# Gated cross-attention and a 16-expert mixture: last token group computed densely, head values held stationary in four column groups, two shorter lists

## The chip, the cores and the metric

The kernel runs on one NeuronCore of a Trainium2 chip. The metric is device microseconds of one execution, as the median of several runs. TensorE (PE) does matmuls and transposes, VectorE (DVE), ScalarE (ACT) and GpSimd (POOL) do the rest, SyncE (SP) issues most DMAs. A profile names instructions by engine and by line of the kernel (L1227 is line 1227).

## The reference, cut to what matters

16 sequences of 256 tokens (4096 rows of 256 numbers) attend, with 16 heads of 16 columns, to 16 contexts of 77 rows. Then each row goes through two shared experts and the best 4 of 16 routed experts (hidden width 128).

```python
scores = jnp.einsum('bhtd,bhsd->bhts', q, k) * scale + attn_mask[None, None, :, :]
scores = jnp.where(pad, -jnp.inf, scores)
probs = jax.nn.softmax(scores, axis=-1)
out = jnp.einsum('bhts,bhsd->bhtd', probs, v)          # then Wo, bo
x = x + jnp.tanh(g_xattn[0]) * attention(_layernorm(x), ctx)
...
up_s = jnp.einsum('th,seh->tse', xt, shared_up)
shared = jnp.einsum('tse,she->th', jax.nn.gelu(up_s, approximate=False), shared_down)
probs = jax.nn.softmax(xt @ router_w.T, axis=-1)
topk_p, topk_i = jax.lax.top_k(probs, TOP_K)
gate = jnp.zeros_like(probs).at[jnp.arange(n)[:, None], topk_i].add(topk_p)
up_r = jnp.einsum('th,reh->tre', xt, routed_up)
act = jax.nn.gelu(up_r, approximate=False) * gate[:, :, None]
routed = jnp.einsum('tre,rhe->th', act, routed_down)
x = x + jnp.tanh(g_ffn[0]) * (shared + routed)
```

The input `fside_SxS2_0` (the attention mask that is added) is not zero, the padding mask is empty, and everything is in float32.

## The kernel before, in words

The 4096 rows are eight groups of 512 rows: four tiles of 128 rows, or two halves of 256 rows (one sequence each). For each group `n` the steps are: LN1 and its transposes (XT), queries (Q), scores (S), the row maximum (MAX), exponentials (EXP), transposes of the exponentials (PT), head outputs (PV), the transpose of those (OT), the output projection (O), LN2, the transpose of its rows (X2), the router (R, GATE, RK, IDX), the shared experts (U, W).

Scores: a matmul uses 32 rows of TensorE (two heads of a block-diagonal `k_blk`), and `scores` issues the matmuls of `ROW_GROUPS` groups of rows in turn, each into a PSUM bank of its own. `exps` (L747) runs one ACT instruction per head, 8 per half tile, 512 in all. `head_outputs` takes per tile ten matmuls: the transposed exponentials are stationary (128 columns), and `v_blk` moves, 136 columns wide: 128 of values in block form and 8 of ones that give the sums. `take_heads` (L928, L930) inverts the sums and multiplies.

Routed experts: after the router, GpSimd writes each row four times into lists in DRAM, one per expert, by indirect DMAs (SCAT, L1190: 16 for a group). Groups 0 to 4 fill list set 0, groups 5 to 7 list set 1 (`SEGS`). When the last group of a set has been written, DVE works out a table of blocks (TABLE), SP writes pads behind the lists (PADS, L611, 16 DMAs) and loads the table, and the blocks of 128 rows are worked through in pairs: 48 pairs for set 0, 32 for set 1. A pair `q` is: two loads on SP (RIN, L638) into a ring of `XG` = 10, TURN (four transposes, L1402), STAGE (DVE copies the expert's weights), UP (L1227), gelu (L793), DOWN (L1428), the scaled rows into one of `YR` buffers by ACT or DVE in turn, and two indirect DMAs on GpSimd to the rows' places in `ys` (SPREAD, L1200). Pairs of set 0 run between the attention steps of groups 5 to 7. At the end each of the 32 tiles is fetched (FETCH, L653, 640 KB), added up on DVE (SUM, L1127 to L1131) and stored (STORE, L659); `CR` fetched tiles are in flight at once.

The order on each engine is written out: `DUE` holds for every step a number, and an engine's steps run in the order of these numbers. PSUM has eight banks, handed out from the same numbers. An engine takes its steps strictly in that order, SP too.

Of the kernel before, what the change touches and what calls it, by code (L numbers as in the profile page):

```python
# [1525 lines left out]
```

## Time and profile before

| | |
|---|---|
| time, median of 3 runs | 646.08 us (645.59 to 648.07) |
| time of the profiled execution | 645.03 us |
| its span, first to last instruction | 643.2 us |
| PE busy | 530.0 us (82%) |
| ACT busy, DVE busy | 393.2 us, 392.6 us (61% each) |
| POOL busy | 312.7 us (49%) |
| DMA | 106.62 MB, mean 166 GB/s |

The profiled execution's time is 1.83 us longer than its span, and 1.05 us below the median. Busy times are shares of the whole span; the kernel goes through stages with different limits, so they are to be read by stage.

### The profile page before, as it was taken

What the parts mean: (1) busy time and instruction counts of PE and PEld (TensorE: products, weight loads), DVE (VectorE), ACT (ScalarE), POOL (GpSimd) and SP (SyncE); (2) the same over time, 40 slices, a digit from 0 to 9 for tenths busy, and PEclk for the clock granted to TensorE, in tenths of its full rate; (3) what the DMA queues carried; (4) which work ended last, traced back from release to release, by engine and by line L of the source; (5) the groups of instructions that cost most, each with busy time, mean ns of one, the idle gap of its engine ahead of it and who ended that gap; (6) DMA issues with size and microseconds to landing.
All of it is one profiled execution on the core that took longest, in us unless ns stands there. A gap on an engine that the chain in (4) does not pass through costs nothing.

```text
span 643.2 us, 12044 instructions
## 1 busy us (share of the span) xinstructions
PE 530.0 (82%) x3576; PEld 442.7 (69%) x3576; DVE 392.6 (61%) x1275; ACT 393.2 (61%) x1009; POOL 312.7 (49%) x319
## 2 busy tenths in 40 slices
PE   4999998999999999996989988999893499988000
PEld 3567967878687777886879778888772478877000
DVE  3658678668969597856633364654471165667554
ACT  2486879877969688785955568987551155544000
POOL 2001027127073550720787775577777477777300
PEclk9899999899999997996989999999898599989555
DMA  6348314206133250676555655445549799897885
GB/s 205 93 94 328 68 37 155 55 27 185 12 128 88 62 153 9 81 195 191 146 179 160 189 161 152 141 125 170 175 77 192 238 332 322 301 349 286 291 280 197
DMA packets 91719, 106.62 MB, mean 166 GB/s; under 512 B 43124, under 2 KB 77434, under 8 KB 90984
## 3 DMA queue, kind: packets, MB, share of 16 engines
q1 hardware_dynamic: 77832, 72.13, 40.3%
q0 software_dynamic: 13824, 33.72, 15.0%
q8 instruction: 30, 0.49, 0.3%
q14 instruction: 33, 0.27, 0.2%
HBM read 61.03 MB, written 53.28 MB: 178 GB/s over the span
## 4 chain that ended last, share of the span: by engine, by line
PE 32%; POOL 21%; DMA 13%; SPq 12%; DVE 10%; issue 10%; ACT 2%; DVEq 0%; POOLq 0%; ACTq 0%
PE bank L1227 23%; POOL ys L1200 16%; POOL xs L1190 4%; DMA soft<-ys 4%; SPq L611 4%; PE bank L1303 3%; SPq L572 3%; SPq L583 3%; DMA out_rows<-xn 2%; DMA x_in<-in_x 2%; PE bank L1291 2%; PE bank L1428 2%; DMA tab_row<-tab_d 1%; PE bank L1402 1%; DVE soft L911 1%
## 5 line engine op out<-in xcount | busy, mean ns | idle before, releaser
L1200 POOL DMA_INDIRECT ys<-y_sb,early x160 | 162.6, 1016 | 63.5 <-issue 45.5
L1190 POOL DMA_INDIRECT xs<-xrow,slot x128 | 127.5, 996 | 102.8 <-DVE slot L1032 66.5
L747 ACT ACTIVATE soft<-soft,nmx 128x77 f32<-128x77 f32 x512 | 133.8, 352 | 17.9 <-DVE nmx L920 17.8
L1227 PE MATMUL bank<-x_t,w_up 128*128 128x128 f32 x640 | 87.7, 292 | 4.1 <-issue 4.1
L1227 PEld LDWEIGHTS bank<-x_t,w_up 128*128 128x128 f32 x640 | 84.5, 206 | 8.8 <-issue 7.2
L1428 PE MATMUL bank<-w_ffn,hid 128*128 x320 | 82.7, 393 | 4.9 <-ACT hid L793 3.2
L1227 PE MATMUL bank<-v_blk,soft 128*128 128x136 f32 x640 | 84.4, 289 | 1.3 <-ACT soft L754 1.2
L1227 PEld LDWEIGHTS bank<-v_blk,soft 128*128 128x128 f32 x640 | 81.1, 198 | 4.7 <-issue 3.1
L1109 DVE COPY w_up<-w_ffn 128x256 f32 x160 | 41.5, 306 | 68.3 <-PE bank L1227 40.4
L1182 POOL TENSOR_TENSOR rstd<-ve,neg_half 128x2 f32<-128x2 f32 (+1 forms) x24 | 20.0, 833 | 122.5 <-DVE ve L878 122.2
L1428 PEld LDWEIGHTS bank<-w_ffn,hid 128*128 128x128 f32 x320 | 56.6, 193 | 17.0 <-issue 11.5
L1402 PE MATMUL bank<-ident,early 128*128 128x128 f32 x320 | 45.8, 281 | 25.9 <-DMA early<-xs 25.9
L788 ACT ACTIVATE x_t<-bank 128x512 f32<-128x512 f32 x80 | 45.0, 598 | 32.1 <-PE bank L1402 31.4
L793 ACT ACTIVATE hid<-bank 128x256 f32<-128x256 f32 x80 | 30.3, 384 | 50.3 <-PE bank L1227 48.0
L1402 PEld LDWEIGHTS bank<-ident,early 128*128 128x128 f32 x320 | 38.5, 146 | 30.0 <-issue 27.8
L911 DVE SCALAR_TENSOR_TENSOR soft<-bank,am_b 128x308 f32<-128x308 f32 x128 | 53.5, 469 | 8.7 <-PE bank L1291 8.5
L1119 DVE TENSOR_SCALAR y_sb<-bank,early 128x256 f32<-128x256 f32 x80 | 34.9, 477 | 33.6 <-PE bank L1428 25.1
L754 ACT ACTIVATE soft<-bank 128x512 f32<-128x512 f32 (+1 forms) x96 | 45.9, 523 | 14.5 <-PE bank L1303 14.3
L801 ACT ACTIVATE y_sb<-bank,early 128x256 f32<-128x256 f32 x80 | 33.5, 470 | 25.6 <-PE bank L1428 22.2
L920 DVE TENSOR_REDUCE nmx<-soft 128x8 f32<-128x616 f32 x64 | 48.5, 784 | 0.3
L1303 PE MATMUL bank<-ident,soft 128*128 128x128 f32 x320 | 47.1, 282 | 1.7 <-DVE soft L911 0.8
L1303 PEld LDWEIGHTS bank<-ident,soft 128*128 128x128 f32 x320 | 37.8, 145 | 8.7 <-issue 5.2
(108 smaller groups left out, 753.9 us busy)
## 6 DMA issues: line engine op xcount, KB each, us to landing
early<-xs SPq DMA_DIRECT2D x160, 129.0 KB, 2.5
...
out_rows<-xn SPq DMA_DIRECT2D x32, 128.0 KB, 4.7
ys<-y_sb,early POOLq DMA_INDIRECT x160, 3.9
```

Of the source, the lines that this page charges most:

```text
L747: last = nc.scalar.activation(s, s, ACT.Exp, bias=nmx[:, r, HPC * c + h:HPC * c + h + 1])
L754: nc.scalar.activation(p_t[:, t % 2, 4 * i:4 * i + k, :].rearrange("p k n -> p (k n)"), bank(u)[:, 0:k * P], ACT.Copy).then_inc(bank_free[ ...
L788: nc.scalar.activation(x_t[:, q % 2, :], bank(u)[:, :], ACT.Copy).then_inc(bank_free[BANK[u]], 1)
L911: nc.vector.scalar_tensor_tensor(out=scr[:, (TILES * n + t) % RS, c, o:o + QW].rearrange("p (h s) -> p h s", h=QH), in0=bank(u)[:, 0:QW].r ...
L920: nc.vector.tensor_reduce(nmx[:, r, HPC * c:HPC * c + HPC], scr[:, r, c, 0:HALF].rearrange("p (h s) -> p h s", h=HPC), X, ALU.max, negate= ...
L1109: last = nc.vector.tensor_copy(w_up[:, q % 2, b, :], w_ffn[:, bass.ds(e, 1), 0:2 * P].rearrange("p a n -> p (a n)"))
L1190: nc.gpsimd.indirect_dma_start(xs[s][:, :], bass.IndirectOffsetOnAxis(ap=slot[:, n % 2, t, k:k + 1], axis=0), xrow[:, n % 2, t, k, :], Non ...
L1200: nc.gpsimd.indirect_dma_start(ys[s][:, :], bass.IndirectOffsetOnAxis(ap=xg[:, q % XG, b, E:E + 1].bitcast(U32), axis=0), y_sb[:, q % YR, ...
L1227: mm = nc.tensor.matmul(dst, lhs, rhs, start=k == 0, stop=k == len(pairs) - 1)
L1303: mm = nc.tensor.transpose(bank(u)[:, (k - 4 * i) * P:(k - 4 * i + 1) * P], scr[:, (TILES * n + t) % RS, k // HCH, (k % HCH) * P:(k % HCH ...
L1402: mm = nc.tensor.transpose(bank(u)[:, (C * b + c) * P:(C * b + c + 1) * P], xg[:, r, b, c * P:(c + 1) * P], ident[:, :])
L1428: mm = nc.tensor.matmul(bank(u)[:, b * E:(b + 1) * E], hid[:, q % 2, b * P:(b + 1) * P], w_ffn[:, bass.ds(e, 1), 2 * P:4 * P].rearrange("p ...
```

## The change

Four things change. (1) The last group (7) is no longer routed through lists: `SEGS` is ((0, 5), (5, 7)), so set 1 has 24 pairs, and group 7's 16 scatters, ranks, slots and row copies go. All 16 experts run on all 512 rows of group 7: per expert `all_up` (two matmuls of 512 columns), a gelu of 512 columns, `all_down` (four matmuls of 256 columns in two halves), and DVE adds each expert's output times a gate that is zero where the expert was not picked. SP stores these rows straight from `x_res`. (2) In the head outputs the values are stationary, 32 columns (two heads) at a time, in four column groups of TensorE, and the transposed exponentials of both tiles of a half move, 256 columns; the output is already transposed. The sums come from `accum_out` of the exponentials on ACT; DVE inverts them spread over 512 columns (RCP), TensorE transposes these (RD, in place of OT), ACT copies them back, DVE multiplies. (3) Scores use four row groups. (4) `YR` goes from 5 to 4, `CR` from 4 to 6, and the `DUE` numbers of all steps are new. In the new order of PE, when DOWN of pair 47 (the last of set 0) has been issued, there remain 22 TURN, 24 UP and 24 DOWN, one X2, the router and the shared experts of group 7, and all 16 dense experts; behind the last DOWN stand 9 dense ups and 20 of the 32 dense downs.

```diff
-ROW_GROUPS = 2
+ROW_GROUPS = 4
...
-VW = P + HPC
+CG, CH = P // 32, 2
...
-SEGS = ((0, 5), (5, 8))
+SEGS = ((0, 5), (5, 7))
+ROUTED = SEGS[-1][1]
...
-XG, YR, CR = 10, 5, 4
+XG, YR, CR = 10, 4, 6
...
-        v_blk = sb("v_blk", [P, 2, C, HCH, VW])
-        soft = sb("soft", [P, 2 * NCH * P + RS * C * HSP])
+        v_blk = sb("v_blk", [P, 2, C, CG, CH, 2 * D])
+        soft = sb("soft", [P, TILES * NCH * P + RS * C * HSP])
...
-                    wait_full(sp, ("PV", ((b - 2) // BPG, 2 * (b % BPG) + 1)))
+                    wait_full(sp, ("PV", ((b - 2) // BPG, b % BPG)))
...
+            def store_out(j):
+                for t in (2 * j, 2 * j + 1):
+                    wait_free(sp, ("DW", (N_ROUTED - 1, j)))
+                    sp.dma_start(out_v[(G - 1) * TILES + t], x_res[:, (G - 1) % 2, t, :]).then_inc(out_stored, 16)
...
-                        for c in range(C):
-                            sp.dma_start(v_blk[:, r, c, :, P:VW], ones_c).then_inc(ones_in, 16)
...
             def exps(n, t, c):
                 act.wait_ge(max_done, 2 * (TILES * n + t) + c + 1)
+                if n:
+                    act.wait_ge(rden_done, BPG * (n - 1) + t // 2 + 1)
...
-                    last = nc.scalar.activation(s, s, ACT.Exp, bias=nmx[:, r, HPC * c + h:HPC * c + h + 1])
+                    hh = HPC * c + h
+                    last = nc.scalar.activation(s, s, ACT.Exp, bias=nmx[:, r, hh:hh + 1],
+                                                accum_out=p_sum[:, t, hh:hh + 1])
...
-            def take_ot(n, j):
+            def take_sums(n, j):
+                u = ("RD", (n, j))
                 wait_full(act, u)
+                nc.scalar.activation(r_den[:, :], bank(u)[:, :], ACT.Copy).then_inc(bank_free[BANK[u]], 1)
...
+            def gelu_all(e):
+                u = ("DU", (e,))
+                wait_full(act, u)
+                nc.scalar.activation(hid_s[:, e % 2, :], bank(u)[:, :], ACT.Gelu).then_inc(bank_free[BANK[u]], 1)
...
+            def invert_sums(n, j):
+                dve.wait_ge(exp_done, 2 * (TILES * n + 2 * j + 2))
+                sums = p_sum[:, 2 * j:2 * j + 2, :].rearrange("p t h -> p (t h)")
+                nc.vector.reciprocal(r_den[:, :].rearrange("p (k d) -> p k d", d=D), bc_last(sums, D)).then_inc(rden_done, 1)
+
+            def take_heads(n, j):
+                u = ("PV", (n, j))
+                if n:
+                    wait_full(dve, ("O", (n - 1, j)))
                 wait_full(dve, u)
...
+                wait_free(dve, ("RD", (n, j)))
+                nc.vector.tensor_tensor(o_t[:, :, T * j:T * j + T], bank(u)[:, :].rearrange("p (c n) -> p c n", c=C),
+                                        r_den[:, :].rearrange("p (c n) -> p c n", c=C), ALU.mult)\
+                    .then_inc(bank_free[BANK[u]], 1)
...
+            def gated_out(e, j):
+                u = ("DW", (e, j))
+                if e == 0:
+                    dve.wait_ge(gated, 2)
+                wait_free(dve, ("DW", (e - 1, j)) if e else ("W", (G - 1, j)))
+                wait_full(dve, u)
+                for t in (2 * j, 2 * j + 1):
+                    rows = x_res[:, (G - 1) % 2, t, :]
+                    last = nc.vector.scalar_tensor_tensor(out=rows, in0=bank(u)[:, (t % 2) * E:(t % 2 + 1) * E],
+                                                          scalar=r_gate[:, t, e:e + 1], in1=rows,
+                                                          op0=ALU.mult, op1=ALU.add)
+                last.then_inc(bank_free[BANK[u]], 1)
...
+            def head_outputs(n, j):
+                u, b = ("PV", (n, j)), BPG * n + j
+                pe.wait_ge(vblk_loaded[b % 2], 16 * len(V_PIECES) * (b // 2 + 1))
+                refill(u)
+                for t in (2 * j, 2 * j + 1):
+                    for i in range(3):
+                        wait_free(pe, ("PT", (n, t, i)))
                 for c in range(C):
-                    mm = whole(bank(u)[:, c * VW:(c + 1) * VW], [(p_t[:, t % 2, HCH * c + k, :], v_blk[:, b % 2, c, k, :])
-                                                                 for k in range(HCH)])
+                    for k in range(CH):
+                        for g in range(CG):
+                            mm = nc.tensor.matmul(bank(u)[32 * g:32 * g + 32, c * T:(c + 1) * T],
+                                                  v_blk[:, b % 2, c, g, k, :], p_t[:, 2 * j:2 * j + 2, HCH * c + g + k, :],
+                                                  start=k == 0, stop=k == CH - 1)
                 mm.then_inc(bank_full[BANK[u]], 1)
...
+            def all_up(e):
+                u = ("DU", (e,))
+                if e == 0:
+                    pe.wait_ge(wr_in, 16)
+                refill(u)
+                whole(bank(u)[:, :], [(w_ffn[:, N_SHARED + e, c * P:(c + 1) * P], x2_t[:, c, :]) for c in range(C)])\
+                    .then_inc(bank_full[BANK[u]], 1)
+
+            def all_down(e, j):
+                u = ("DW", (e, j))
+                refill(u)
+                wait_free(pe, ("DU", (e,)))
+                for t in (2 * j, 2 * j + 1):
+                    mm = nc.tensor.matmul(bank(u)[:, (t % 2) * E:(t % 2 + 1) * E], hid_s[:, e % 2, t * P:(t + 1) * P],
+                                          w_ffn[:, N_SHARED + e, 2 * P:4 * P], start=True, stop=True)
                 mm.then_inc(bank_full[BANK[u]], 1)
```

## Rows read from the trace of the kernel before

**Rows 1.** The page's busy times: engine, us (share of span), instructions.
```profile
span 643.2 us, 12044 instructions
PE 530.0 (82%) x3576; PEld 442.7 (69%) x3576; DVE 392.6 (61%) x1275; ACT 393.2 (61%) x1009; POOL 312.7 (49%) x319
```

**Rows 2.** Windows by stage: length, busy us (count) per engine, PEclk, DMA share, GB/s.
```profile
50.00:250.00 200.00, 190.16 (x1372) 155.23 (x1371) 156.28 (x542) 158.93 (x454) 75.50 (x79) 0.98 0.34 102
...
306.30:508.30 202.00, 172.56 (x1149) 150.15 (x1147) 96.11 (x338) 123.68 (x276) 148.81 (x149) 0.94 0.56 160
508.30:602.00 93.70, 78.07 (x508) 69.43 (x508) 55.12 (x146) 42.65 (x96) 66.82 (x64) 0.92 0.91 314
602.00:643.20 41.20, 0.00 (x0) 0.00 (x0) 21.64 (x43) 0.00 (x0) 0.00 (x0) 0.50 0.74 242
```

**Rows 3.** The page's chain that ended last, shares of the span by engine.
```profile
PE 32%; POOL 21%; DMA 13%; SPq 12%; DVE 10%; issue 10%; ACT 2%; DVEq 0%; POOLq 0%; ACTq 0%
```

**Rows 4.** Timeline of POOL at stage ends: start, us, instruction, [idle before].
```profile
306.33 1.13 POOL L1190 DMA_INDIRECT xs<-xrow,slot  x1 [27.79 <-DVE slot L1032]
...
506.00 0.98 POOL L1200 DMA_INDIRECT ys<-y_sb,early  x1 [0.41 <-DVE y_sb L1119]
507.28 0.98 POOL L1200 DMA_INDIRECT ys<-y_sb,early  x1 [0.30 <-issue]
515.36 0.98 POOL L1200 DMA_INDIRECT ys<-y_sb,early  x1 [7.10 <-ACT y_sb L801]
...
600.62 1.38 POOL L1200 DMA_INDIRECT ys<-y_sb,early  x1 [0.30 <-issue]
```

**Rows 5.** Timeline of SP and PE between list set 0 and list set 1.
```profile
478.63 14.40 SPq L611 DMA_DIRECT2D xs<-in_pad  x16
...
506.88 1.08 PE L1402 MATMUL bank<-ident,early 128*128 128x128 f32 x4 [17.80 <-DMA early<-xs]
```

**Rows 6.** Groups by line and shape: busy us, mean ns of one | idle before.
```profile
L747 ACT ACTIVATE soft<-soft,nmx 128x77 f32<-128x77 f32 x512 | 133.8, 352 | 17.9 <-DVE nmx L920 17.8
...
L1227 PE MATMUL bank<-v_blk,soft 128*128 128x136 f32 x640 | 84.4, 289 | 1.3 <-ACT soft L754 1.2
...
L1291 PE MATMUL bank<-k_blk,q_t 32*128 32x154 f32 x512 | 35.2, 315 | 5.0 <-DVE soft L911 3.5 <-DVE early L853 1.1 <-DVE x_res L940 0.4
...
L1227 PE MATMUL bank<-x_t,w_ffn 128*128 128x512 f32 x64 | 30.1, 596 | 0.0
L1227 PE MATMUL bank<-w_ffn,hid_s 128*128 128x256 f32 x128 | 30.1, 382 | 0.8 <-ACT hid_s L783 0.8
...
L1127 DVE TENSOR_TENSOR soft<-soft 128x512 f32<-128x512 f32 x32 | 22.0, 688 | 27.9 <-DMA soft<-ys 27.7
...
L928 DVE RECIPROCAL rden<-bank 128x16 f32<-128x16 f32 x32 | 8.1, 253 | 17.6 <-PE bank L1227 17.5
...
L815 ACT ACTIVATE g_tan<-g_raw 128x2 f32<-128x2 f32 x1 | 0.2, 194 | 0.0
```

**Rows 7.** Windows: exponentials (first two rows), head outputs, scores alone.
```profile
50.00:250.00 200.00, 87.89 (x317) 0.98 0.34 102
306.30:508.30 202.00, 29.02 (x84) 0.94 0.56 160
...
50.00:250.00 200.00, 54.56 (x400) 52.09 (x400) 0.00 (x0) 0.98 0.34 102
...
50.00:250.00 200.00, 22.30 (x328) 16.60 (x328) 0.98 0.34 102
```

**Rows 8.** Timelines: one run of 8 exponentials, one of 16 score matmuls.
```profile
231.32 2.09 ACT L747 ACTIVATE soft<-soft,nmx 128x77 f32<-128x77 f32 x8
...
225.46 0.82 PE L1291 MATMUL bank<-k_blk,q_t 32*128 32x154 f32 x16
```

**Rows 9.** The page's DMA issues: KB each, median us to landing.
```profile
out_rows<-xn SPq DMA_DIRECT2D x32, 128.0 KB, 4.7
ys<-y_sb,early POOLq DMA_INDIRECT x160, 3.9
```

More of the change, by code:

```diff
@@ L93 @@
     "PE": {
[37 rows of a table removed]
-        "TURN": (27964, 28008, 28346, 28390, 29023, 29067, 29701, 29745, 30666, 30710, 31565, 31609, 32071, 32115,
[11 rows of a table removed]
-        "DOWN": (28479, 28744, 29327, 29422, 30197, 30292, 30571, 30926, 31205, 31470, 31881, 31976, 32387, 32526,
[5 rows of a table removed]
[41 rows of a table added]
+        "TURN": (27693, 27737, 28338, 28382, 29142, 29186, 29822, 29910, 30780, 30824, 31194, 31965, 32274, 32678,
[9 rows of a table added]
+        "DOWN": (28598, 28863, 29448, 29543, 30406, 30501, 30912, 31007, 31282, 31775, 31870, 32491, 32766, 33045,
[4 rows of a table added]
     },
     "ACT": {
-        "K": (864, 1004, 3901, 3961, 4508, 4678,),
@@ new lines @@
+        "X2": (5462, 7547, 9961, 11779, 13919, 15687, 17882, 19600, 22209, 23300, 27069, 27283, 30086, 36274, 43666,
+            46804,),
+        "REXP": (8097, 12256, 16164, 20077, 23777, 27710, 36598, 47170,),
+        "U": (8167, 8482, 12276, 12942, 16184, 16850, 20097, 20763, 24834, 25209, 27730, 28704, 38249, 38493, 47536,
+            47687,),
+        "DU": (49208, 50058, 51285, 51458, 53029, 53882, 54511, 54779, 55300, 55473, 55994, 56167, 56688, 56861,
+            57382, 57555,),
+        "TURN": (27918, 27968, 28604, 28654, 29444, 29494, 30438, 30488, 30852, 30902, 31266, 32087, 32346, 32750,
[9 rows of a table added]
@@ new lines @@
+        "RCP": (3616, 6020, 8105, 9824, 11367, 13747, 15263, 17562, 19144, 21544, 23153, 25298, 26867, 30238, 38949,
+            41343,),
+        "PV": (4497, 6642, 8729, 10404, 12614, 14288, 16522, 18208, 20435, 22073, 24215, 25592, 28068, 34924, 39766,
+            44316,),
+        "O": (4903, 6988, 9064, 10713, 13067, 14636, 17008, 18517, 20757, 22382, 24640, 25979, 29103, 35233, 40075,
+            44951,),
+        "LN2": (4987, 7072, 9220, 10986, 13151, 14753, 17092, 18634, 21095, 22538, 25178, 26135, 29243, 35317, 40231,
+            45035,),
@@ new lines @@
+        "LN2B": (5224, 7309, 9680, 11301, 13681, 15323, 17622, 19282, 21721, 22853, 26801, 26927, 29775, 35927,
+            43473, 45387,),
+        "R": (7882, 12045, 16011, 19892, 23657, 27621, 36540, 47112,),
+        "GATE": (8165, 12284, 16192, 20105, 23885, 27738, 36789, 47423,),
+        "IDX": (8804, 12807, 16748, 20835, 24380, 29425, 37505,),
+        "W": (9142, 9340, 13370, 13543, 17267, 17484, 21215, 21365, 26255, 26333, 30098, 30389, 39165, 39581, 48202,
+            48280,),
+        "DW": (49788, 49950, 51077, 51177, 51881, 51981, 52081, 52725, 53258, 53522, 54251, 54351, 54866, 54966,
+            55066, 55166, 55560, 55660, 55760, 55860, 56270, 56370, 56470, 56570, 56980, 57080, 57180, 57280, 57690,
+            57790, 57890, 57990,),
@@ new lines @@
+        "TABLE": (24718, 37827,),
+        "STAGE": (26993, 27264, 28143, 28211, 29181, 29363, 30036, 30176, 30716, 31300, 31368, 31667, 31803, 32302,
[4 rows of a table added]
+        "DOWN": (29013, 29685, 30624, 31210, 31898, 32614, 33305, 33787, 34239, 35437, 36276, 37181, 38287, 38618,
+            40375, 40884, 41728, 42102, 42516, 42934, 43539, 44028, 44690, 45515, 46011, 46565, 47333, 48513, 48947,
+            50243, 50708, 51553, 52354, 53168, 53977, 54606,),
+        "SUM": (46655, 46862, 47178, 47985, 48358, 48665, 49037, 49454, 49633, 50088, 50860, 51277, 51726, 52181,
+            52508, 52825, 53636, 54088, 54451, 54696, 55960, 56115, 56670, 56825, 57380, 57535, 58090, 58245,),
@@ new lines @@
+        "L_S": (3855,),
+        "W_IN": (3687, 4191,),
+        "KOUT": (1671, 4737, 7482,),
+        "VOUT": (2217, 2301, 3729, 3813, 5662, 6188, 6474, 7524,),
+        "KB": (1167, 1713, 2343, 4999, 7146, 8465, 9751, 10878, 14073, 15083, 17915, 18996, 21761, 23107, 26824,
+            29092,),
+        "VB": (2679, 3183, 4233, 6642, 8801, 10374, 12417, 14451, 16358, 18293, 20239, 22139, 23793, 26236, 28546,
+            34924,),
+        "X1": (9426, 13629, 17570, 21451, 28504, 30475, 39667,),
@@ new lines @@
+        "MASKIN": (0, 1125, 5593, 9604, 11940, 16019, 19900, 24297,),
+        "OUT": (57998, 58098,),
+        "TABLE1": (25186, 38295,),
+        "TABLE": (26740, 39511,),
+        "PADS": (25228, 38337,),
+        "RIN": (27160, 27429, 27530, 27631, 27732, 27832, 27933, 28034, 28135, 28404, 29548, 29787, 30639, 30893,
[4 rows of a table added]
+        "FETCH": (46212, 46254, 46296, 46338, 46380, 46422, 48283, 48460, 48502, 48770, 49770, 50131, 50508, 50651,
+            50857, 51315, 52495, 52950, 53086, 53317, 55173, 55215, 55257, 55299, 55341, 55383, 56770, 56815,),
@@ L292, in indices @@
         return pairs
+    if step == "DU":
+        return [(e,) for e in range(N_ROUTED)]
+    if step == "DW":
+        return list(product(range(N_ROUTED), range(BPG)))
     ranges = {
-        "K": (len(KW), C), "KOUT": (len(KW),), "V": (V_UNITS,), "VOUT": (V_UNITS,), "KB": (B,), "VB": (B,), "W_IN": (2,), "L_1": (1,),
+        "K": (len(KW), C), "KOUT": (len(KW),), "V": (V_UNITS,), "VOUT": (V_UNITS,), "KB": (B,), "VB": (B,), "W_IN": (2,),
         "L_S": (1,),
         "XT": (G, C), "Q": (G, C), "S": (G, TILES, QN), "MAX": (G, TILES, C), "EXP": (G, TILES, C),
-        "PT": (G, TILES, 3), "PV": (G, TILES), "SCAT": (G, TILES), "U": (G, N_SHARED),
+        "PT": (G, TILES, 3), "SCAT": (ROUTED, TILES), "U": (G, N_SHARED), "COPY": (ROUTED, BPG),
+        "RK": (ROUTED,), "IDX": (ROUTED,), "X1": (ROUTED,), "OUT": (BPG,),
         "TABLE": (len(SEGS),), "TABLE1": (len(SEGS),), "PADS": (len(SEGS),),
-        "FETCH": (G * TILES,), "SUM": (G * TILES,), "STORE": (G * TILES,)}
-    by_half = ("OT", "O", "LN2", "RT2", "LN2B", "COPY", "X2", "W")
+        "FETCH": (ROUTED * TILES,), "SUM": (ROUTED * TILES,), "STORE": (ROUTED * TILES,)}
+    by_half = ("PV", "RCP", "RD", "O", "LN2", "RT2", "LN2B", "X2", "W")
     return list(product(*[range(k) for k in ranges.get(step, (G, BPG) if step in by_half else (G,))]))
@@ L311 @@
     ORDER[_engine] = [(_step, _idx) for _, _, _step, _idx in sorted(_all)]
-TAKER = {"K": "ACT", "V": "DVE", "XT": "ACT", "Q": "ACT", "S": "DVE", "PT": "ACT", "PV": "DVE", "OT": "ACT", "O": "DVE",
-         "X2": "ACT", "R": "DVE", "RK": "DVE", "U": "ACT", "W": "DVE", "TURN": "ACT", "UP": "ACT"}
+TAKER = {"K": "ACT", "V": "DVE", "XT": "ACT", "Q": "ACT", "S": "DVE", "PT": "ACT", "PV": "DVE", "RD": "ACT", "O": "DVE",
+         "X2": "ACT", "R": "DVE", "RK": "DVE", "U": "ACT", "W": "DVE", "DU": "ACT", "DW": "DVE", "TURN": "ACT", "UP": "ACT"}
 def place_units():
@@ L347, in block_program @@
 def block_program(nc, x, ctxT, mask, attn_mask, g_x, g_f, wkvT, wqoT, bqk, bo, bv, wffn, wr, ident_c, tri_c, const_c,
-                  ones_c, pad, out):
+                  pad, out):
     with ExitStack() as es:
@@ L582, in value_blocks @@
                 for h8, s0, rows, k, p0 in V_PIECES:
-                    sp.dma_start(v_blk[p0:p0 + rows, r, :, k, D * h8:D * h8 + D],
+                    g, h = h8 // 2, h8 % 2
+                    sp.dma_start(v_blk[p0:p0 + rows, r, :, g, k - g, D * h:D * h + D],
                                  v_b[s0:s0 + rows, :, D * h8:D * h8 + D]).then_inc(vblk_loaded[r], 16)
@@ L675, in _ @@
             for step, idx in ORDER["SP"]:
-                if step == "L_1":
-                    for r in range(2):
-                        for c in range(C):
-                            sp.dma_start(v_blk[:, r, c, :, P:VW], ones_c).then_inc(ones_in, 16)
-                elif step == "L_S":
+                if step == "L_S":
                     sp.dma_start(w_rt[:, :], wr).then_inc(rt_in, 16)
@@ L713, in _ @@
                     store(*idx)
+                elif step == "OUT":
+                    store_out(*idx)
+            sp.wait_ge(out_stored, 16 * TILES)
             for r in range(CR):
-                sp.wait_ge(c_out[r], 16 * len(range(r, G * TILES, CR)))
+                sp.wait_ge(c_out[r], 16 * len(range(r, ROUTED * TILES, CR)))
         @block.scalar
@@ L829, in _ @@
                     take_u(*idx)
+                elif step == "DU":
+                    gelu_all(*idx)
                 elif step == "TURN":
@@ L995, in pick_experts @@
                     .then_inc(selected, 1)
+                if n >= ROUTED:
+                    dve.wait_ge(selected, n + 1)
+                    nc.vector.tensor_tensor(r_gate[:, :, :], r_prob[:, :, :], r_sel[:, :, :], ALU.mult).then_inc(gated, 1)
+                    dve.wait_ge(gated, 1)
+                    nc.vector.tensor_scalar(r_gate[:, :, :], r_gate[:, :, :], g_tan[:, 1:2], None, ALU.mult)\
+                        .then_inc(gated, 1)
+                    return
+                s = SEG_OF[n]
                 if n == 0:
@@ L1462, in _ @@
                     shared_down(*idx)
+                elif step == "DU":
+                    all_up(*idx)
+                elif step == "DW":
+                    all_down(*idx)
                 elif step == "RK":
@@ L1514 @@
         "const": const.astype(np.float32),
-        "ones": (head_of == np.arange(HPC)).astype(np.float32),
         "pad": np.tile(np.where(np.arange(ROW) == E, 2.0, 0.0).astype(np.float32), (P, 1)),
```

157 lines of the change are left out of this document (51 added, 106 removed), and 222 rows, old and new, of the table DUE.

## The prediction

> **What bounds the kernel now.** I read the busy times first: PE is busy for 82% of the span, no other engine for more than 61% [rows 1]. That average hides stages, so I cut the span where the work changes [rows 2, 4]: A, up to 306.3 us, attention of groups 0 to 4 and part of 5; B, to 508.3, the 48 pairs of set 0 between the attention of groups 5 to 7; C, to 602, the 32 pairs of set 1; D, to 643.2, fetch, sum, store. The chain that ended last gives PE 32% and POOL 21% [rows 3], and the windows say where each has its part:
>
> - A: PE is busy 190.2 of 200 us between 50 and 250, a share of 0.951; ACT has 0.795, DVE 0.78 [rows 2]. PE binds, ACT is not far behind.
> - B: POOL binds. It issues 144 indirect DMAs there (16 scatters for each of groups 5, 6, 7 and 96 spreads), at a pitch of 1.28 us (506.00 to 507.28) [rows 4]: 184 of 202 us. The reader is to see that POOL's busy share of 0.74 [rows 2] misses the fixed 0.30 us before each.
> - Between B and C: group 7's scatters come last, then 16 pads (14.4 us on SP), then the table; PE stands for 17.8 us [rows 5].
> - C: 32 pairs in 78.07 us of PE, 2.44 us each, with DMA at a share of 0.91 [rows 2].
> - D: PE has nothing; 12 tiles take 41.2 us from the last spread's end to the end, 3.4 us each [rows 2, 4].
>
> **The change, part by part.** *Head outputs.* Before, 40 instructions for a half took 54.56/10 = 5.46 us [rows 7]. Now there are 32 (two for each of 16 matmuls), 256 columns wide. Ordinary ones of that width cost 30.1/128 = 0.235 us [rows 6]; if the four column groups do not run at once, a half costs 7.5 us, and that is the upper bound. The nearest row for groups that do is the score run: 16 instructions of 154 columns in two row groups in 0.82 us [rows 8], 51 ns each, 85 ns for 256 columns; four groups at once would give half of that. So 1.4 to 2.7 us if they overlap; I take 2.0. Ten halves in A's 200 us: 34 us less PE. *Scores.* They take 22.3 us there [rows 7]; four row groups save between nothing (all four banks must be free) and half; I take 5.
>
> The Trainium skill ("TensorEngine Tiling (Array Packing)", Key Properties) says that changing the tiling mode drains TensorE, which speaks against more tiled runs. The score row shows what idle time stands before tiled runs now: 5.0 us in all, at 64 runs 0.08 us each, and all of it laid to DVE [rows 6]. With 32 more changes of mode that is 2.6 us of PE, where PE no longer binds; by the rule alone there is a cost without a figure.
>
> *Sums from ACT's accumulator.* No row shows one. An exponential lasts 352 ns [rows 6] and eight take 2.09 us [rows 8], a pitch of (2.09 - 0.352)/7 = 0.248 us, so neighbours overlap by 0.104. Lower bound: nothing. If a sum needs an instruction of its own, the nearest row is the shortest on ACT, two columns in 194 ns [rows 6]: 0.09 us with the overlap, 0.194 without, 0.298 if it also takes away the overlap of the exponential. I take 0.09, since all else on ACT overlaps. For VectorE, the skill ("VectorE: DVE Perf Modes", Two Vector instructions with no wait between them) counts an operation that writes out its accumulator as two instructions; no run here shows it for ACT.
>
> *So stage A:* PE falls to 190.2 - 34 - 5 = 151 of 200 us. ACT rises by 317 x 0.09 = 28.5 [rows 7] to 187.4, a share of 0.937, where PE stood at 0.951. One bound takes the place of the other: 0 us. The page just named first warns (PSUM Bottleneck) that a faster TensorE leaves the emptying of PSUM as the limit. By the PE rows alone A would lose up to 39 us; by that rule, nothing.
>
> *DVE* loses 32 small inversions (0.253 us [rows 6]) and 32 multiplications and gains 16 inversions and 16 multiplications of 512 columns. For the inversion the bounds are 0.69 us (another DVE operation with 512 columns [rows 6]) and 8.1 (all of the 253 ns scaling with its 16 columns); I take 0.69, with which DVE stays about level. At 8.1 DVE would bind A, at 44 us more. The copy of the inverted sums replaces that of the head outputs, size for size.
>
> *Stage B.* Group 7's 16 scatters go: 128 DMAs at 1.28 are 164 us. Of the 18 us in which POOL stood before I leave half: 173, so POOL ends set 0 at 479 instead of 508 (bounds 470 to 488). PE keeps up: 172.6, less three halves (9) and less group 7's router and shared experts (2 + 2 x 1.88 + 2 x 1.88, about 10), which move behind, is 154, a share of 0.89; ACT 123.7 + 84 x 0.09 = 131 [rows 2, 7]. Set 1 now ends with group 6, so its table and pads fall into B. There SP waits behind 14.4 us of pads [rows 5] with the loads of pair 35 next in its queue; PE's TURN waits for those, then POOL. The ring of 10 pairs, at 2.56 us of POOL a pair, covers 25.6 us. The hole of 17.8 us on PE goes.
>
> *Behind B.* PE has done pair 47 some 5 us before its spreads end, so at 474. It still has 24 pairs without two TURNs (24 x 2.44 - 1.1 = 57.5), group 7's 10, and the dense experts: 64 instructions of the shared-up kind and 128 of the shared-down kind, as many as the whole kernel ran of each, so 30.1 + 30.1 [rows 6]. Sum 127.7; at A's share of 0.951 that takes 134, to 608. The pairs were measured at a clock of 0.92; with PE busy throughout (0.98 between 50 and 250 [rows 2]) they lose some 3: 605. Then the last add on DVE (1 us) and a store that lands in 4.7 us [rows 9]: 611. Other engines: POOL has 48 spreads, 61 us. Set 1's tail, 8 tiles at 3.4 = 28 us, starts when the last DOWN is spread; behind it PE has 9 x 1.88 + 20 x 0.94 = 36 us, so the tail is covered. Four buffers for the spreads give 4 x 2.56 = 10 us against a landing of 3.9 [rows 9]: nothing.
>
> **Sum.** A 0, B 29 less; after B the same 135 us or slightly less (479 to 611), because stage D's waiting is filled with dense work. Span 611.5; with 1.83 outside the span and 1.05 to the median, **615 us**; its own range is 604 to 627 (POOL's holes at either bound, PE's share 0.93 to 0.97).
>
> **Rivals.**
>
> 1. *The accumulator makes ACT the bound* (the other side). ACT reaches PE's old share at (190.2 - 158.9)/317 = 0.099 us per sum. Each further 0.01 costs 428 sums outside B x 0.01/0.951 = 4.5 us, so the gain is gone at 0.16. At 0.194: 43 us more, 658; at 0.298: 705. For: ACT is in order and each sum follows its exponential. Against: its neighbours overlap today.
> 2. *Column groups run one after the other.* 7.5 us a half: PE in A's 200 us is 190.2 + 20.6 - 5 = 206, 16 us more time, 5 in the rest of A, and 7 in B, where PE's share passes 0.95. 643: faster by a hair, no change, or slower.
> 3. *In-order waits behind B.* 28 tiles (768 KB each) and 24 pairs (514 KB) are 34 MB, 108 us at C's 314 GB/s, under PE's 134. But DVE takes sums and dense adds in one order, and the sums waited 27.7 us for 32 fetches [rows 6]; 24 us of it would land on an engine that has about 100 of 134 us to do, and banks come free late: some 15 us, 630. SP's pads past the ring's cover are of this kind.
> 4. *A shrinks.* A sum that costs nothing leaves ACT at 0.795: up to 33 us, half of it 598.
>
> **Chances.** Forecast 0.56; rival 1 0.13 (with the slow inversion), 2 0.09, 3 0.14, 4 0.08. About 0.5% (3.2 us) is what a measurement of this kernel tells from no change. Faster by more: 0.56 + 0.08 + 0.13 + 0.03 of rival 2 = 0.80. Within: 0.01 + 0.03 + 0.02 = 0.06. Slower: 0.03 of rival 2 and 0.11 of rival 1 = 0.14. The range for 8 in 10 takes in rivals 3 and 2 and half of 4: 598 to 646.
>
> **What would show it.** In A, PE's share falls to about 0.75 and ACT's rises to about 0.94; eight exponentials with their sums take 2.7 to 2.9 us (3.6 in rival 1). A head-output run of 32 instructions lasts 2 us (7.5 in rival 2). POOL's last spread of set 0 ends near 479, with no hole before the next. PE is busy from there to some 6 us before the end, and DVE's waits for fetches stay off its path (rival 3 shows PE waiting for banks that DVE empties). I am wrong if ACT's pitch is over 0.35 us, if PE has holes after 480, or if A's end moves by more than 10 us.

## The result and the profile after

The changed kernel takes 650.15 us (median of 4 runs, 649.07 to 650.60) and the kernel before 645.84 beside it (645.59 to 648.07): a ratio of 1.0057, interval 1.0031 to 1.0083. It is slower by half a per cent, where 615 us and a gain were forecast, and 650.15 lies above the range. The page's span, busy times and chain that ended last, in the places of [rows 1, 3]:

```profile
span 648.7 us, 12371 instructions
PE 550.9 (85%) x3508; PEld 414.9 (64%) x3508; DVE 445.5 (69%) x1258; ACT 444.5 (69%) x1515; POOL 278.8 (43%) x287
...
PE 48%; ACT 17%; DVE 16%; issue 7%; POOL 6%; DMA 3%; another core or an unknown queue 2%; SPq 1%; DVEq 0%; ACTq 0%; POOLq 0%
```

POOL and the DMAs have nearly left the chain (POOL 21% to 6%, DMA 13% to 3%), which fits the forecast for B and the end; ACT and DVE have come in (2% to 17%, 10% to 16%), which fits no step of it. The windows by stage, cut where POOL's work cuts them, first the 200 us that [rows 2] begin with (length, busy us of PE, PEld, DVE, ACT, POOL, then PEclk, DMA share, GB/s):

```profile
50.00:250.00 200.00, 162.25 (x1081) 112.11 (x1080) 150.53 (x425) 165.18 (x653) 57.14 (x60) 0.81 0.28 82
...
353.40:529.50 176.10, 154.74 (x1085) 130.22 (x1084) 96.17 (x294) 126.05 (x339) 131.41 (x133) 0.97 0.63 176
529.50:642.30 112.80, 112.59 (x582) 87.87 (x580) 89.80 (x234) 42.92 (x87) 50.92 (x49) 1.00 0.75 269
642.30:648.70 6.40, 0.01 (x1) 0.00 (x0) 3.89 (x9) 0.00 (x0) 0.00 (x0) 0.73 0.37 123
```

The cuts come from POOL's timeline (start, us, instruction, idle time before it), as in [rows 4]:

```profile
353.43 1.13 POOL L1251 DMA_INDIRECT ys<-y_sb,early  x1 [32.59 <-ACT y_sb L820]
...
528.53 0.99 POOL L1251 DMA_INDIRECT ys<-y_sb,early  x1 [0.30 <-issue]
529.83 0.99 POOL L1251 DMA_INDIRECT ys<-y_sb,early  x1 [0.30 <-issue]
...
612.35 0.99 POOL L1251 DMA_INDIRECT ys<-y_sb,early  x1 [0.30 <-issue]
```

| stage | before, us | forecast | after | after less before |
|---|---|---|---|---|
| A, to the first DMA of POOL's long run | 306.3 | 306.3 | 353.4 | +47.1 |
| B, to the last spread of set 0 | 202.0 | 173 | 176.1 | -25.9 |
| behind B | 134.9 | 132.5 | 119.2 | -15.7 |

B and what follows gave 41.6 us where 31.4 were forecast: no hole between set 0 and set 1 (528.53 to 529.83), PE busy for 112.59 of 112.80 us, 6.4 us of tail. A took 47.1 away. From the last scatter of group 0 to that of group 4, POOL's timeline has 195.4 us (123.1 to 318.5), 48.85 us a group; before it was 163.9 (113.1 to 277.0), 40.98. So of the 47.1 us, 10.0 had come by group 0's last scatter, 31.5 in groups 1 to 4 and 5.6 behind them. What is new in A, by line and shape (busy us, mean ns of one, idle time before):

```profile
L761 ACT ACTIVATE soft<-soft,nmx 128x77 f32<-128x77 f32 x512 | 176.0, 350 | 7.0 <-DVE nmx L941 6.2 <-issue 0.4
...
L761 ACT ACTIVATION_READ_ACCUMULATOR soft<-soft,nmx 128x1 f32 x512 | 98.1, 192 | 0.7 <-issue 0.7
...
L949 DVE RECIPROCAL r_den<-p_sum 128x512 f32<-128x512 f32 x16 | 53.5, 3347 | 7.4 <-ACT soft L761 7.2
...
L1370 PE MATMUL bank<-soft,v_blk 128*32 128x256 f32 x512 | 39.1, 457 | 0.5 <-ACT soft L769 0.5
...
L1342 PE MATMUL bank<-k_blk,q_t 32*128 32x154 f32 x512 | 30.5, 346 | 7.0 <-DVE soft L932 4.3 <-ACT q_t L750 1.0 <-ACT soft L769 1.0
```

Two things stand out. Each sum is an instruction of its own on ACT; in the timeline the exponentials follow one another in 0.34 us (203.05, 203.41, 203.75) where it was 0.248 [rows 8]:

```profile
203.05 0.36 ACT L761 ACTIVATE soft<-soft,nmx 128x77 f32<-128x77 f32 x1
203.32 0.19 ACT L761 ACTIVATION_READ_ACCUMULATOR soft<-soft,nmx 128x1 f32 x1
203.41 0.34 ACT L761 ACTIVATE soft<-soft,nmx 128x77 f32<-128x77 f32 x1
203.66 0.18 ACT L761 ACTIVATION_READ_ACCUMULATOR soft<-soft,nmx 128x1 f32 x1
203.75 0.34 ACT L761 ACTIVATE soft<-soft,nmx 128x77 f32<-128x77 f32 x1
...
205.46 0.34 ACT L761 ACTIVATE soft<-soft,nmx 128x77 f32<-128x77 f32 x1
205.72 0.18 ACT L761 ACTIVATION_READ_ACCUMULATOR soft<-soft,nmx 128x1 f32 x1
```

And the inversion of 512 columns takes 3.35 us, not 0.69. DVE's and PE's timelines show where it stands:

```profile
110.10 3.35 DVE L949 RECIPROCAL r_den<-p_sum 128x512 f32<-128x512 f32 x1 [0.77 <-ACT soft L761]
113.37 1.43 DVE L941 TENSOR_REDUCE nmx<-soft 128x8 f32<-128x616 f32 x2
...
113.60 1.08 PE L1381 MATMUL bank<-ident,r_den 128*128 128x128 f32 x4 [2.60 <-DVE r_den L949]
114.61 3.64 PE L1370 MATMUL bank<-soft,v_blk 128*32 128x256 f32 x32
```

DVE starts it 0.12 us after the half's last exponential (which ends at 109.98); PE waits 2.60 us for it; DVE's next maxima wait behind it. PE's clock in A is 0.81 where it was 0.98. So three theories stood: the inversion, as a wait for PE or as a block on DVE; the sums on ACT; the clock.

### The profile page after: what moved, and what is told of

It is laid out like the page before. It is cut to its first block, busy times and chain, and to the rows that moved or that the text cites. A ratio compares the mean times of both kernels' runs of the same rounds, so it can differ in the third digit from the quotient of the medians.

```text
span 648.7 us, 12371 instructions
## 1 busy us (share of the span) xinstructions
PE 550.9 (85%) x3508; PEld 414.9 (64%) x3508; DVE 445.5 (69%) x1258; ACT 444.5 (69%) x1515; POOL 278.8 (43%) x287
## 4 chain that ended last, share of the span: by engine, by line
PE 48%; ACT 17%; DVE 16%; issue 7%; POOL 6%; DMA 3%; another core or an unknown queue 2%; SPq 1%; DVEq 0%; ACTq 0%; POOLq 0%
PE bank L1278 27%; ACT soft L761 9%; PE bank L1496 6%; DVE r_den L949 5%; POOL ys L1251 5%; PE bank L1448 4%; PE bank L1370 4%; PE bank L1470 2%; DVE soft L932 2%; PE bank L1316 2%; PE bank L1354 2%; ACT L761 1%; DMA x_in<-in_x 1%; DVE st L892 1%
## 5 line engine op out<-in xcount | busy, mean ns | idle before, releaser
L1251 POOL DMA_INDIRECT ys<-y_sb,early x144 | 146.5, 1017 | 100.5 <-ACT y_sb L820 45.8
L761 ACT ACTIVATE soft<-soft,nmx 128x77 f32<-128x77 f32 x512 | 176.0, 350 | 7.0 <-DVE nmx L941 6.2
L1241 POOL DMA_INDIRECT xs<-xrow,slot x112 | 110.6, 987 | 149.7 <-DVE slot L1066 117.7
L761 ACT ACTIVATION_READ_ACCUMULATOR soft<-soft,nmx 128x1 f32 x512 | 98.1, 192 | 0.7 <-issue 0.7
L1496 PE MATMUL bank<-w_ffn,hid 128*128 x288 | 74.6, 393 | 6.1 <-ACT hid L812 2.4
L1278 PEld LDWEIGHTS bank<-x_t,w_up 128*128 128x128 f32 x576 | 72.5, 194 | 6.7 <-issue 4.6
L1278 PE MATMUL bank<-x_t,w_up 128*128 128x128 f32 x576 | 75.1, 279 | 0.5 <-DVE w_up L1156 0.2
L1278 PE MATMUL bank<-x_t,w_ffn 128*128 128x512 f32 x128 | 68.2, 669 | 0.0
L1496 PEld LDWEIGHTS bank<-w_ffn,hid 128*128 128x128 f32 x288 | 51.7, 193 | 18.4 <-issue 13.2
L949 DVE RECIPROCAL r_den<-p_sum 128x512 f32<-128x512 f32 x16 | 53.5, 3347 | 7.4 <-ACT soft L761 7.2
L1166 DVE TENSOR_SCALAR y_sb<-bank,early 128x256 f32<-128x256 f32 x72 | 31.4, 478 | 29.1 <-PE bank L1496 22.4
L1278 PEld LDWEIGHTS bank<-x_t,w_ffn 128*128 128x128 f32 x128 | 25.8, 215 | 23.0 <-issue 22.7
```

The costliest lines, as they stand in the source:

```text
L761: last = nc.scalar.activation(s, s, ACT.Exp, bias=nmx[:, r, hh:hh + 1], accum_out=p_sum[:, t, hh:hh + 1])
L949: nc.vector.reciprocal(r_den[:, :].rearrange("p (k d) -> p k d", d=D), bc_last(sums, D)).then_inc(rden_done, 1)
L1241: nc.gpsimd.indirect_dma_start(xs[s][:, :], bass.IndirectOffsetOnAxis(ap=slot[:, n % 2, t, k:k + 1], axis=0), xrow[:, n % 2, t, k, :], Non ...
L1251: nc.gpsimd.indirect_dma_start(ys[s][:, :], bass.IndirectOffsetOnAxis(ap=xg[:, q % XG, b, E:E + 1].bitcast(U32), axis=0), y_sb[:, q % YR, ...
L1278: mm = nc.tensor.matmul(dst, lhs, rhs, start=k == 0, stop=k == len(pairs) - 1)
L1496: mm = nc.tensor.matmul(bank(u)[:, b * E:(b + 1) * E], hid[:, q % 2, b * P:(b + 1) * P], w_ffn[:, bass.ds(e, 1), 2 * P:4 * P].rearrange("p ...
```

## The experiments

The ratios are against the kernel before on the same chip, whose median was 648.2 us beside runs 1 to 4, 637.8 beside 5 to 8 and 639.9 beside 9 to 11; the group is taken as above, from group 0's last scatter to group 4's. Each group length and each window comes from one profiled execution; those of runs 1, 3 and 11 took 625.2, 626.4 and 613.5 us, above their medians, so differences of a few tenths of a microsecond a group tell nothing. Windows are of 100 to 250 us.

**1. A short inversion.** Two tiles of 16 heads make 32 sums a row (the expectation says 16); they are inverted, and a copy spreads them.

```diff
-nc.vector.reciprocal(r_den (512 columns), bc_last(sums, D))
+nc.vector.reciprocal(r_inv[:, :], sums).then_inc(inverted, 1)
+dve.wait_ge(inverted, BPG * n + j + 1)
+nc.vector.tensor_copy(r_den (512 columns), bc_last(r_inv[:, :], D))
```

> The inversion of 512 columns (3.35 us, twice a group) is replaced by one of 16 columns and a copy that spreads it over the 512; the result is the same. Three theories of why stage A takes 48.9 us a group (last scatter of group 0 to that of group 4, 195.4 us for 4 groups) where it took 41.0. Theory I, the inversion: it stands between a half's last exponential and the transposes of the inverted sums, and PE and the head outputs wait for it; with about 1 us in its place each half is 2.4 us shorter, 4.8 of the 7.9 us a group, so about 44 us a group, the first spread near 329 instead of 353.4 and 626 us in all. Theory S, the sums on ACT: ACT's 0.342 us for each exponential sets the pace, so the inversion has slack: 650 us, within 5. Theory C, the clock: PE's granted clock fell to 0.76 to 0.83 in A; the inversion matters only through PE's idle time, so 640 to 650 with a clock still under 0.85.

Measured: ratio 0.956 (0.947 to 0.965), median 620.3 us; 41.2 us a group; the first spread at 323.3. By line and shape:

```profile
L953 DVE COPY r_den<-r_inv 128x512 f32<-128x512 f32 x16 | 6.8, 427 | 0.5
L951 DVE RECIPROCAL r_inv<-p_sum 128x32 f32<-128x32 f32 x16 | 5.6, 348 | 8.9 <-ACT soft L763 8.9
```

A's windows:

```profile
50.00:250.00 200.00, 165.91 (x1257) 116.75 (x1256) 153.18 (x499) 187.36 (x751) 76.21 (x79) 0.91 0.33 98
100.00:250.00 150.00, 121.36 (x948) 85.95 (x946) 118.51 (x390) 148.11 (x594) 72.61 (x75) 0.91 0.34 94
```

The short form takes 0.78 us. The group in A comes back to what it was before, PE's clock in A to 0.91, and 0.956 x 645.84 is 617 us, the forecast within 2. ACT's busy time between 50 and 250 is 187.36 us; the forecast had 187.4. The inversion's form is what made the kernel slower than before. That the time then meets the forecast so closely is partly luck: in this profile A ends 17.0 us later than forecast and B takes 180.1 us, 7.1 more, while what follows takes 120.0, 12.5 less, and these cancel.

**2 and 3. No row sums**, alone and with the short inversion; a constant 1 stands in for each sum.

```diff
-last = nc.scalar.activation(s, s, ACT.Exp, bias=..., accum_out=p_sum[:, t, hh:hh + 1])
+last = nc.scalar.activation(s, s, ACT.Exp, bias=...)
```

> Left out: the row sums (the exponentials no longer write an accumulator; a constant 1 stands in for every sum). Eight exponentials should fall back from 2.85 us to about 2.1. Theory S: ACT is 6.0 us a group shorter (64 x 0.094), and the group falls from 48.9 to about 43: 620 us. Theory I: the chain exponentials, inversion, transposes is only shorter by its 16 exponentials of the last tile (1.5 us a half), 3 us a group: 635. Theory C: PE waits less, so the clock rises, at most as much again: 620 to 635 with a clock above 0.9 in A.

> Both edits: the inversion of 16 columns with a copy, and the row sums left out (a constant 1 instead). If the two costs add (I and S are both in the chain), the gain is the sum of the two single ones and the group comes to 38 to 40 us: 600 to 607 us. If either alone sets the pace, this is no better than that one. The forecast had A at its old 41 us a group and 615; if A comes to 41 us or less and the time to 605 to 615, the step of the forecast that sized the inversion and the sums was the whole error.

Measured: 0.987 (0.979 to 0.996), 636.7 us, 46.8 us a group without the sums alone; 0.953 (0.944 to 0.963), 618.6 us, 43.0 a group with both. Against 1.0057 the sums are worth some 12 us while the inversion is long, and nothing that shows once it is short (0.953 against 0.956). The gains do not add.

**4. Fillers for the clock**, on the changed kernel.

```diff
 refill(u)
+for _ in range(5 if 1 <= n <= 4 else 0):
+    nc.tensor.matmul(bank(u), w_ffn[:, 0, 0:P], w_ffn[:, 0, :], start=True, stop=True)
 pe.wait_ge(rden_done, ...)
```

> Five matmuls of 512 columns (0.43 us each at the full clock, 2.1 us) that nobody reads are put on PE in front of each wait for the inverted sums in groups 1 to 4, 40 in all, 17 us of PE at the full clock. They can run inside the wait of 1.9 to 3.3 us that stands there. Theory C: PE is busier, the granted clock in A rises from 0.76 to 0.83 to above 0.9, all matmuls get shorter and the group is shorter by 2 us or more: 640 or less. Theories I and S: PE isn't what A waits for; 650 with a clock that may rise, or a few us more, since some fillers run past the wait.

Measured: 1.011 (1.002 to 1.019), 48.6 us a group. Windows of the changed kernel, then of this one:

```profile
100.00:250.00 150.00, 118.76 (x783) 82.98 (x782) 113.24 (x323) 127.65 (x512) 54.74 (x57) 0.78 0.26 72
160.00:170.00 10.00, 7.35 (x86) 5.15 (x86) 10.00 (x19) 8.31 (x43) 7.60 (x8) 1.00 0.41 117
170.00:180.00 10.00, 3.60 (x29) 2.79 (x30) 8.69 (x24) 9.04 (x47) 3.67 (x4) 0.71 0.39 108
180.00:190.00 10.00, 9.10 (x38) 7.66 (x37) 6.58 (x21) 7.57 (x25) 0.00 (x0) 0.50 0.02 4
```

```profile
100.00:250.00 150.00, 130.32 (x890) 83.87 (x887) 115.56 (x331) 127.39 (x514) 55.10 (x57) 0.92 0.26 72
```

In the changed kernel PE works 3.60 of 10 us (170 to 180) and in the next row, 180 to 190, its granted clock is 0.50, the lower level of 1.2 GHz. The fillers lift A's clock from 0.78 to 0.92 and the group stays at 48.6: the low clock follows PE's idle time, and with these fillers a higher one shortens nothing. That the clock costs nothing is not shown, because the fillers were twice as long as the expectation says. One matmul of 512 columns is two instructions, so five are ten. Two halves of run 4, inversion and PE:

```profile
164.04 3.34 DVE L949 RECIPROCAL r_den<-p_sum 128x512 f32<-128x512 f32 x1
182.81 3.35 DVE L949 RECIPROCAL r_den<-p_sum 128x512 f32<-128x512 f32 x1 [0.82 <-ACT soft L761]
...
165.08 4.46 PE L1379 MATMUL bank<-w_ffn 128*128 128x512 f32 x10
169.37 0.60 PE L1383 MATMUL bank<-ident,r_den 128*128 128x128 f32 x4
184.17 6.54 PE L1379 MATMUL bank<-w_ffn 128*128 128x512 f32 x10
190.54 0.60 PE L1383 MATMUL bank<-ident,r_den 128*128 128x128 f32 x4
```

The inversions end at 167.38 and 186.16, and the transposes start 2.0 and 4.4 us later, behind the fillers; between 100 and 250 us the six delays are 1.9 to 4.7 us. What the clock gave back and what the delay cost are not told apart, so the clock stays open as part of the cost.

**5. The long inversion's time on DVE, with nobody waiting for its result**: the short one, then four more of 128 columns that nobody reads.

```diff
 nc.vector.tensor_copy(r_den ..., bc_last(r_inv[:, :], D)).then_inc(rden_done, 1)
+for k in range(0, 2 * H, 8):
+    nc.vector.reciprocal(r_junk (128 columns), bc_last(r_inv[:, k:k + 8], D)).then_inc(junked, 1)
+    dve.wait_ge(junked, ...)
```

> The kernel with the short inversion (32 columns inverted in 0.35 us, spread by a copy in 0.43) runs four more inversions of 128 columns behind the copy, which nobody reads: DVE has again 3.4 to 4 us a half, a little more than in the changed kernel, but behind the release of the transposes. If the inversion cost its time because PE, ACT and the head outputs waited for it (the chain), the group stays within 2 us of the 41.2 of the short inversion and the time within 617 to 630. If it cost it as load on DVE, whose scores and maxima come later, the group goes back to 48 or more and the time to 645 to 655. In between, both.

Measured: 1.038 (1.027 to 1.049), 664.5 us, 51.6 us a group. DVE's and PE's timelines:

```profile
236.33 0.43 DVE L954 COPY r_den<-r_inv 128x512 f32<-128x512 f32 x1
236.67 3.91 DVE L957 RECIPROCAL r_junk<-r_inv 128x128 f32<-128x128 f32 x4
240.61 0.80 DVE L944 TENSOR_REDUCE nmx<-soft 128x8 f32<-128x616 f32 x1
241.32 0.73 DVE L989 TENSOR_SCALAR xrow<-x_res,mv,rstd 128x256 f32<-128x256 f32 x2
...
236.90 1.09 PE L1391 MATMUL bank<-ident,r_den 128*128 128x128 f32 x4 [0.19 <-DVE r_den L954]
241.87 1.09 PE L1410 MATMUL bank<-ident,xrow 128*128 128x128 f32 x4 [3.89 <-DVE xrow L989]
```

PE no longer waits for the inverted sums (0.19 us), but for the next thing DVE makes (3.89): maxima and rows stand behind the block. 7.8 us of DVE a group cost 10.4, or 1.33 us for each; the long inversion's 5.1 cost 7.65, or 1.5 for each. The theory that only the wait for the result counted has fallen.

**6 and 7. Fillers again**, two ahead of the exponentials of a half's last tile and one ahead of the inverted sums; on run 3's kernel and on run 1's.

```diff
+refill(u)
+for _ in range(2 if 1 <= n <= 4 and i == 0 and t % 2 else 0):
+    nc.tensor.matmul(bank(u), w_ffn[:, 0, 0:P], w_ffn[:, 0, :], start=True, stop=True)
 if i < 2:
     pe.wait_ge(exp_done, ...)
-refill(u)
...
```

> Short inversion, row sums left out (a constant 1 instead), and fillers nobody reads on PE in groups 1 to 4: two of 512 columns ahead of the wait for the last tile's exponentials of a half and one ahead of the wait for the inverted sums (some 2.6 us a group at the full clock). Without the fillers this kernel had ACT at 122 of 150 us in A (it was 148 with the sums), yet 43.0 us a group at a clock of 0.84. If the clock is what holds A there, the fillers lift it above 0.92 and the group falls to 41 or less, the time by 8 us or more to 610 or less. If the order of the work holds it, the clock rises and the time stays at 618 or goes up by the fillers' few us.

> Short inversion with the sums, and the same fillers. ACT was busy 148.1 of 150 us in A. If ACT binds A now, nothing changes but the clock: 41 us a group and 617 within 4 us. If the clock (0.91 in A) still costs something, 2 to 8 us less.

Measured: without sums 0.961 (0.952 to 0.971), 41.3 us a group, clock 0.95 where run 3 had 0.84; with sums 0.970 (0.960 to 0.981), 42.4 a group, clock 0.95. Neither is a gain over its kernel without fillers: the group of run 3 fell from 43.0 to 41.3, but no time followed that the intervals could show. (Run 3's group is from an execution 7.8 us above its median, run 6's from one near it.)

**8. Two row groups for the scores**, on run 1's kernel.

```diff
-ROW_GROUPS = 4
+ROW_GROUPS = 2
```

> Short inversion, and the scores again in two row groups instead of four. The forecast took 5 us of PE in 200 for the four row groups (between nothing and 11), and nothing of the time in A, since ACT binds there: the same 617 within 4 us. If the time goes up by 5 us or more, the four row groups are worth time although PE has slack.

Measured: 0.961 (0.951 to 0.971), 41.1 us a group; PE is busy 123.69 of 150 us where four row groups had 121.36. Four row groups save 2.3 us of PE in 150 (the forecast took 5 in 200), and no time.

**9 to 11. No row maxima**, to take 5.7 us a group off DVE: on the changed kernel, on run 1's, and on run 6's.

```diff
-nc.vector.tensor_reduce(nmx[...], scr[...], X, ALU.max, negate=True).then_inc(max_done, 1)
+nc.vector.memset(nmx[...], 0.0).then_inc(max_done, 1)
```

> The changed kernel with its inversion of 512 columns, but the row maxima left out (0 stands in for each; 64 reductions of 0.78 us on DVE become memsets of 8 columns, some 0.06 us). The run before this one showed that DVE time behind the release of the transposes costs as much as time in front of it. If the inversion cost its time as a block in DVE's order (5.1 us more a group than the short one), taking 5.7 us a group of other work off DVE gives it back: about 42 us a group and 615 to 628. If the wait for the inverted sums is the cost (the chain from the last exponential to the transposes), that wait is still there: 47 us a group or more, 640 to 650.

> Short inversion and no row maxima (0 in their place), sums kept. The group took 41.2 us with ACT at 148 of 150 us and 41.3 with the sums left out and fillers on PE (ACT at 128 of 150, DVE at 119). If ACT sets A's pace, as the forecast had it, 41 us a group stays and the time is 617 within 4. If DVE's order of work sets it, the group falls to 36 to 39 us and the time by 10 or more, to 607 or less, down to where ACT is full (ACT has 40.7 us of work a group, so not under 40.7 if its work can't shrink: then 614).

> Short inversion, no row sums (1 in their place), no row maxima (0 in their place), fillers on PE that keep the clock. ACT is lighter by 6 us a group and DVE by 5.7. If DVE set the 41.3 us of this kernel with maxima, the group falls to 36 to 38 us and the time to about 595. If PE's own order with its waits sets it (PE was at 134 of 150 us), it stays at 40 to 41 and 612 to 617.

Measured: 0.996 (0.993 to 1.000), 44.8 us a group; 0.950 (0.942 to 0.958), 40.85; 0.946 (0.938 to 0.954), 40.7. PE's wait in run 9 (us in all, times, longest) and A's windows in run 10 and in run 11:

```profile
PE bank L1379 <- DVE r_den L947: 15.7, 7, 3.0
```

```profile
100.00:250.00 150.00, 122.75 (x955) 87.77 (x953) 99.81 (x392) 149.13 (x602) 71.96 (x75) 0.90 0.33 94
```

```profile
100.00:250.00 150.00, 135.59 (x1004) 94.04 (x1002) 100.75 (x394) 129.86 (x361) 73.10 (x76) 0.94 0.34 95
```

Run 9 lies between its two theories and splits the cost in A. A lighter DVE gives back 4.05 of the 7.65 us a group that the long inversion costs (48.85 to 44.8, against 41.2). The rest is the wait: 15.7/7 = 2.2 us a half, 4.5 a group, against 44.8 - 40.85 = 3.95 between runs 9 and 10, which differ in the inversion alone. In run 10 ACT is busy 149.13 of 150 us, and DVE's 19 us less than in run 1 shorten the group by 0.35 at most: with the short inversion and the sums ACT is full, as the forecast had it. It is not the only bound, since runs 6 and 11 take 41.3 and 40.7 us with ACT at 128 and 130.

The whole time doesn't split as the group does. Against the kernel before, the lighter DVE is worth 0.0094 with the long inversion (1.0057 to 0.996), some 6 us, though the groups of A alone are 16 us shorter; with the short one it is worth 0.956 to 0.950, which the intervals don't tell from nothing. Runs 9 and 10, on one chip, still differ by 28.7 us (637.95 and 609.26). Of the 27.3 us between their profiled spans 18.4 lie in A and 9.5 in B, and B takes anything from 169.9 to 180.1 us in these runs, in no order that the inversion explains. So the split is one of A's groups.

## Why the prediction was wrong

- **The step that failed** is the price of the inversion, and with it that DVE's time was counted as load without a wait: "For the inversion the bounds are 0.69 us (another DVE operation with 512 columns [rows 6]) and 8.1 (all of the 253 ns scaling with its 16 columns); I take 0.69, with which DVE stays about level." It measured 3.35, and with the short form in its place the kernel gains 4.4% (run 1). The trace of before had the slope; beside the 253 ns of 16 columns [rows 6] stands the router's inversion of 4:

```profile
L972 DVE RECIPROCAL r_rcp<-r_sum 128x4 f32<-128x4 f32 x8 | 1.4, 178 | 0.3
```

  (253 - 178)/12 = 6.25 ns a column, so 178 + 508 x 6.25 = 3353 ns for 512; 3347 was measured. I bounded by another operation and by proportion, and didn't look for the same operation at a second size. The Trainium skill ("VectorE: DVE Perf Modes", First, the fixed hardware budget) says that the reciprocal is an iterated division with a repeat count of 8, unlike simple operations; the trace agrees in kind: the multiplication of 512 columns takes 0.69 us, the copy 0.43, the inversion 3.35. It would have spoken against 0.69.
- **How it costs** was also wrong. The working counted load: a DVE under 0.8 busy could take some. By that working even 3.35 us would have cost nothing: DVE's 156.3 us in A's 200, less 20 x (0.253 + 0.424) for the small inversions and multiplications of ten halves, plus 10 x (3.35 + 0.69), are 183, a share of 0.92, under the 0.951 at which it lets an engine bind. The small multiplications of before:

```profile
L930 DVE TENSOR_TENSOR o_n<-bank,rden 128x256 f32<-128x256 f32 x32 | 13.6, 424 | 1.1
```

  So the price alone does not explain the miss. The block cost 7.65 us a group for 5.1 us more of DVE (3.35 - 0.78, twice), in the groups of A about half through PE's wait and half through DVE's queue (run 9; run 5 shows that the queue costs without any wait for the result). How much of either is PE's lower clock, 0.78 against 0.91, is not separated. Busy shares hid it: PE 0.81, ACT 0.83, DVE 0.75, and all three waited for one another. The prediction's own test caught it: A's end moved by 47.1 us where 10 was the limit, while ACT's pitch of 0.344 us stayed under 0.35.
- **The sum on ACT** was right: (205.46 - 203.05)/7 = 0.344, and 0.344 - 0.248 = 0.096 us of pitch against 0.09 taken, eight exponentials in 2.85 us (203.05 to 205.90 with the last read) against 2.7 to 2.9. Each is 192 ns and overlaps its neighbours. ACT at 0.94 and A's group unchanged came out in run 1 (187.36 us, 41.2 us a group); in run 10 ACT is full there. What holds A at 40.7 us in run 11, with ACT at 130 and DVE at 101 of 150 us, was not settled; PE with its fillers is at 136.
- **Column groups** overlap: 32 instructions in 1.93 us (304.27) at the full clock against 2.0 taken, 3.64 at the lower level. Rival 2 is out. The Trainium skill's rule that changes of the tiling mode drain TensorE ("TensorEngine Tiling (Array Packing)", Key Properties) shows no price in idle time here: before these 16 runs it is 0.5 us in all, before the score runs 7.0, nearly all of it laid to ACT and DVE.
- **Stage B** was sized well: 176.1 against 173. **Behind B** it was too long by 13. The forecast's 127.7 us of PE count from pair 47's DOWN, which ends at 524.0 here; from there to 642.3 PE is busy 117.4 of 118.3 us, at a clock of 1.00 where the pairs had been measured at 0.92. The dense experts come at 3.44 us for 8 ups and 3.45 for 16 downs (631.81, 635.26, 638.70), 55 us in all where 60.2 were taken; the rest is the pairs and group 7's own steps.
- **No rival was what happened.** Rival 1 came nearest, with "the slow inversion" in the brackets of its chance: the other side, but by DVE's block instead of a full ACT.
- With the short inversion A still ends 17.0 us later than before (323.3 against 306.3): 6.8 by group 0's last scatter, 1.0 in groups 1 to 4, and 9.2 behind them. The two ends are not the same instruction: before, four scatters of group 5 open POOL's run, the first at 306.33 [rows 4], and the spreads follow; in the new order spreads open it. The first spread before, then the first spread and the first of those scatters in run 1:

```profile
313.18 1.08 POOL L1200 DMA_INDIRECT ys<-y_sb,early  x1 [0.30 <-DVE y_sb L1119]
...
323.28 1.04 POOL L1256 DMA_INDIRECT ys<-y_sb,early  x1 [33.71 <-ACT y_sb L822]
...
329.11 1.17 POOL L1246 DMA_INDIRECT xs<-xrow,slot  x1 [0.19 <-issue]
```

  From first spread to first spread A is 10.1 us later, from scatter to scatter 22.8. What makes group 0 6.8 us later was not taken apart. That the new head outputs are worth anything without the dense group was not tried either.

Run 1's kernel beats both: 0.956 against the kernel before.
